# Fourier mode mix: each product as four of 16 columns on the four column quarters, and one copy of 128 partitions per ky

## The diff under test

The spectrum's order of images in XS is turned from group-major to position-major, so that the eight images of one position lie side by side. Each product of 64 columns becomes four of 16 columns (two parts times eight images), one per image position; each has the same weights and writes its own 32 partitions of PSUM. One ky fills two banks of 128 partitions by 192 columns, and four ky are in flight instead of two. A ky is then copied by one instruction of 128 partitions by 384 elements, by ScalarE for even and by VectorE for odd ky. Counts of signals follow.

```diff
@@ -206,8 +206,8 @@
                     row, part = B // 2 * j + QB * g, slice(XY // 2 * r, XY // 2 * (r + 1))
                     sp.dma_start(y_img[row:row + QB, part], QO[h.start:h.start + QB, j, part]).then_inc(s_yout, 16)
 
-    MIXED = 2 * KY
-    OCOPIES = QB * KY
+    MIXED = KY
+    OCOPIES = KY // 2
     NDMA = 4 + 4 + 4 * QB + 4
 
     def keep_clock(pe, bank, n):
@@ -284,7 +284,7 @@
 
         src = ps[C * b:C * (b + 1), bank:bank + 3, 0:384].rearrange("p g (k m) -> p g k m", k=4)[:, :, :, 48 * c + 24 * h:48 * c + 24 * h + 24]
         r = 64 * h + 32 * c
-        dst = XS[r:r + 32].rearrange("p (g k) x s b -> p g k (x s) b", g=3)[:, :, :, :, QB * q + (b ^ 2 * (q % 2))]
+        dst = XS[r:r + 32].rearrange("p (g k) x s b -> p g k (x s) b", g=3)[:, :, :, :, NQ * (b ^ 2 * (q % 2)) + q]
         return op(dst, src)
 
     def act_copy(dst, src):
@@ -393,33 +393,30 @@
         pe.wait_ge(s_xd, 8 * NQ * (m + 1))
         keep_clock(pe, 0, 1)
         for k in range(KY):
-            for g in range(2):
-                if k >= 2:
-                    pe.wait_ge(s_od if g else s_oa, m * OCOPIES + 4 * (k - 1))
-                for j in range(6 * g, 6 * g + 6):
-                    for h in range(2):
-                        mm = pe.matmul(ps[0:C, 4 * (k % 2) + 2 * g + h, 64 * (j % 6):64 * (j % 6) + 64],
-                                       W[64 * h:64 * h + 64, k, j, :],
-                                       XS[64 * h:64 * h + 64, k, j].rearrange("p s b -> p (s b)"), start=True, stop=True)
-                mm.then_inc(s_mix, 1)
-
-    def o_copy(op, k, g, b):
-        bank = 4 * (k % 2) + 2 * g
-        src = ps[0:C, bank:bank + 2, 0:384].rearrange("p h (m q b) -> p h m q b", q=NQ, b=QB)[:, :, :, :, b]
-        dst = O[C * b:C * (b + 1), :, k // 2, 64 * (k % 2):64 * (k % 2) + HK].rearrange("p q (h g m) -> p g h m q", h=2, g=2)[:, g]
+            if k >= 4:
+                pe.wait_ge(s_od if k % 2 else s_oa, m * OCOPIES + k // 2 - 1)
+            for j in range(KX // 2):
+                for h in range(2):
+                    r = slice(64 * h, 64 * h + 64)
+                    for b in range(QB):
+                        mm = pe.matmul(ps[C * b:C * (b + 1), 2 * (k % 4) + h, 2 * NQ * j:2 * NQ * (j + 1)], W[r, k, j, :],
+                                       XS[r, k, j, :, NQ * b:NQ * (b + 1)], start=True, stop=True)
+            mm.then_inc(s_mix, 1)
+
+    def o_copy(op, k):
+        src = ps[:, 2 * (k % 4):2 * (k % 4) + 2, 0:KX * NQ].rearrange("p h (m q) -> p h m q", q=NQ)
+        dst = O[:, :, k // 2, 64 * (k % 2):64 * (k % 2) + HK].rearrange("p q (h m) -> p h m q", h=2)
         return op(dst, src)
 
     def act_mix(act, m):
-        for k in range(KY):
-            act.wait_ge(s_mix, m * MIXED + 2 * k + 1)
-            for b in range(QB):
-                o_copy(act_copy, k, 0, b).then_inc(s_oa, 1)
+        for k in range(0, KY, 2):
+            act.wait_ge(s_mix, m * MIXED + k + 1)
+            o_copy(act_copy, k).then_inc(s_oa, 1)
 
     def dve_mix(dve, m):
-        for k in range(KY):
-            dve.wait_ge(s_mix, m * MIXED + 2 * k + 2)
-            for b in range(QB):
-                o_copy(nc.vector.tensor_copy, k, 1, b).then_inc(s_od, 1)
+        for k in range(1, KY, 2):
+            dve.wait_ge(s_mix, m * MIXED + k + 1)
+            o_copy(nc.vector.tensor_copy, k).then_inc(s_od, 1)
```

## What the kernel has to compute

```python
def _fourier_layer(v, W1, W2):
    B, C, Sx, Sy = v.shape                      # 32, 32, 64, 64; M1 = M2 = 12
    x_ft = jnp.fft.rfft2(v)
    out1 = jnp.einsum('bixy,ioxy->boxy', x_ft[:, :, :M1, :M2], W1)
    out2 = jnp.einsum('bixy,ioxy->boxy', x_ft[:, :, -M1:, :M2], W2)
    out_ft = jnp.zeros((B, C, Sx, Sy // 2 + 1), jnp.complex64)
    out_ft = out_ft.at[:, :, :M1, :M2].set(out1)
    out_ft = out_ft.at[:, :, Sx - M1:, :M2].set(out2)
    return jnp.fft.irfft2(out_ft, s=(Sx, Sy))
...
for i in range(L):                              # L = 4
    x1 = _fourier_layer(v, W1, W2)
    x2 = jnp.einsum('bcxy,cd->bdxy', v, w_w[i]) + w_b[i][None, :, None, None]
    v = x1 + x2
    ...                                         # batch norm; relu but in the last layer
```

## The kernel as it stood

| | |
|---|---|
| time, median of 3 runs | 2646.31 us (2643.15 to 2651.16) |
| the profiled execution | 2643.97 us, span 2642.1 us |
| TensorE products, busy | 2032.6 us (77%), 28163 records |
| TensorE weight loads, busy | 1568.1 us (59%), 28163 records |
| VectorE, busy | 1558.7 us (59%), 3417 |
| ScalarE, busy | 1068.8 us (40%), 1902 |
| granted TensorE clock, mean | 0.861 |

### Profiler output for the unedited kernel

One profiled execution on the slowest core, in us unless ns is written; L12 is line 12 of the kernel. 1 busy time (PEld: TensorE's weight loads), 2 busy tenths in 40 slices (PEclk: granted clock), 3 DMA queues, 4 the chain that ended last, 5 costly groups with the idle time before them and its releaser, 6 DMA issues. The chain is left out here.

```text
span 2642.1 us, 63476 instructions
## 1 busy us (share of the span) xinstructions
PE 2032.6 (77%) x28163; PEld 1568.1 (59%) x28163; DVE 1558.7 (59%) x3417; ACT 1068.8 (40%) x1902; POOL 138.5 (5%) x83
## 2 busy tenths in 40 slices
PE   5489778987889877975886677766777777756997
PEld 3366656666665665634665465645666666655775
DVE  7456666666666666645555554454666666664454
ACT  6435665557545765432322323333221222222332
POOL 7100000000000000001000000000000000011000
PEclk8789888998889988997988889888887887775998
DMA  3200001000010000011000000000000000000001
GB/s 132 86 7 3 3 3 37 2 3 2 2 37 2 3 3 2 1 26 43 1 1 1 1 1 1 1 1 1 2 2 2 2 2 2 2 1 1 1 1 24
DMA packets 20796, 29.60 MB, mean 11 GB/s; under 512 B 16773, under 2 KB 18822, under 8 KB 19401
## 3 DMA queue, kind: packets, MB, share of 16 engines
q1 hardware_dynamic: 20524, 25.55, 3.3%
HBM read 23.45 MB, written 2.10 MB: 10 GB/s over the span
## 5 line engine op out<-in xcount | busy, mean ns | idle before, releaser
L575 ACT ACTIVATE fno_V<-ps,fno_wb_col 128x512 f32<-128x512 f32 x256 | 164.3, 687 | 211.1 <-DVE fno_XS L523 211.1
L523 DVE BATCH_NORM_STATS2 fno_XS<-ps 128x6 f32<-128x512 f32 x256 | 165.8, 690 | 132.3 <-PE ps L475 132.3
L323 DVE COPY fno_stage<-ps 128x512 f32<-128x512 f32 x200 | 137.8, 691 | 132.5 <-PE ps L230 127.7
L291 ACT ACTIVATE fno_XS<-ps 32x288 f32<-32x288 f32 x256 | 171.7, 671 | 43.9 <-PE ps L258 35.4
L288 DVE COPY fno_XS<-ps 32x288 f32<-32x288 f32 x256 | 172.0, 672 | 28.0 <-PE ps L258 17.9
L475 PEld LDWEIGHTS ps<-fno_iy,fno_XS 48*128 48x128 f32 x2048 | 124.2, 187 | 104.3 <-issue 104.3
L297 ACT ACTIVATE fno_V<-fno_V,fno_agg 128x512 f32<-128x512 f32 x192 | 148.3, 807 | 4.0 <-DVE fno_agg L559 2.6
L475 PE MATMUL ps<-fno_iy,fno_XS 48*128 48x128 f32 x2048 | 148.7, 285 | 0.0
L472 PE MATMUL ps<-fno_V,fno_conv 64*64 64x512 f32 x1024 | 140.2, 617 | 0.7
L230 PE MATMUL ps<-fno_ident,fno_V 128*128 128x128 f32 x768 | 134.6, 304 | 0.0
L241 PE MATMUL ps<-fno_fy,fno_stage 128*32 128x48 f32 x6400 | 117.3, 219 | 13.4 <-DVE fno_stage L323 7.2
(11 more groups left out here) (377 smaller groups left out, 4262.6 us busy)
## 6 DMA issues: line engine op xcount, KB each, us to landing
fno_W<-in_modes SPq DMA_DIRECT2D x4, 2304.0 KB, 9.0
fno_V<-in_zero SPq DMA_DIRECT2D x2, 2800.0 KB
out<-H SPq DMA_DIRECT2D x6, 256.0 KB, 4.7
H<-in_txt SPq DMA_DIRECT2D x4, 256.0 KB, 5.1
fno_V<-in_zero SPq DMA_DIRECT2D x2, 400.0 KB
fno_V<-in_grid SPq DMA_DIRECT2D x2, 336.0 KB
fno_XS<-in_x SPq DMA_DIRECT2D x1, 512.0 KB
fno_V<-in_lifts SPq DMA_DIRECT2D x1, 512.0 KB
```

What stands on the lines that cost most here:

```text
L291: return nc.scalar.activation(dst, src, ACT.Copy)
L323: nc.vector.tensor_copy(VB[t % 3].rearrange("p t n -> p (t n)"), ps[:, t % 3, :]).then_inc(s_vb, 1)
L523: nc.vector.bn_stats(stats[:, unit(p, s, e), :], ps[:, 4 + 2 * (s % 2) + e, :]).then_inc(s_st, 1)
L575: act.activation(V[:, 2 * p + e, 512 * s:512 * (s + 1)], ps[:, 4 + 2 * (s % 2) + e, :], ACT.Identity, bias=wb_col[:]).then_inc(s_vw, 1)
```

## A guess before measuring

The prediction took TensorE's pace to bound the changed mix: 2304 x 9 ns = 20.7 us, plus 1.5, is 22.2 us against 25.9, saving 3.7 us in three layers, 11 in all: 2635 us, between 2608 and 2685.

## Timing with the edit

The edit cost 4.9% of the run time.

The changed kernel takes 2779.6 us (median of 4 runs, 2777.83 to 2781.87) where the kernel before takes 2645.1 us beside it: a ratio of 1.0489, 95% interval 1.0467 to 1.0511. That is 134 us slower. The span of the profiled execution grew by 135.2 us, from 2642.1 to 2777.3 us.

The account below looks back on a forecast made before the run.

Parts of the forecast that it names:

- The copies were the limit before: Mix, layers 2 to 4: 48 ScalarE copies fill 24.45 of 25.9 us; six of 0.9 us take 5.4 us per engine.
- The pace of the products: Mix on TensorE: 9 ns for each 16-column record, so 2304 records take 20.7 us a layer.
- if the stream of instructions keeps up: Condition on TensorE's 9 ns a record in the mix: instructions arrive fast enough for 2304 records a layer.
- the strongest way to the other side: Mix's instruction packets cost 2 us each, 16 ns a pair: stage 38 us, kernel near 2684 us; slower had chance 0.32.
- the prediction's own sum: Layers 2 to 4: 2304 records a layer times the time per record, plus 1.5 us for last copy and signals, against 25.9.
- The likeliest case: Mix of layers 2 to 4 at 9 ns a record: 22.2 us against 25.9, kernel 2635 us; faster had chance 0.52.
- Layer 1 is free: Layer 1's mix: nothing can be gained, as the turn of O waits 26.92 us for the zero rows.

## Review

### Why the prediction was wrong

It forecast a time of 2635 us, 11 us faster, between 2608 and 2685, and 2779.6 us was measured.

**Main cause.** TensorE waits for its own instructions. The change makes four products of each one, so a layer's mix has 2304 records of load and product, 4608 instructions or 18 packets of 16 KB, where it had 4.5. Over the whole kernel 13824 instructions more came in 54 packets more, 256 each. While TensorE consumes them faster than they come, a packet with its 128 records arrives every 3.67 us. The second layer's mix is 2.2 us for 236 records at hand, a wait of 2.5 us, 16 periods of 3.67 us, and 1.4 us from the last 20 records to the turn of the results: 64.8 us, against 25.9 before. TensorE idled 153.5 us ahead of these products, released by nothing that the profile shows. Two runs tie the gaps to instructions. With one wait instruction more for every second product the kernel took 2861.08 us, and the gaps moved from every 128 records to every 114, which is again 256 instructions. With half of the products a burst of 128 records grew from 1.45 to 1.91 us, yet the period stayed at 3.45 to 3.73 us; the mix took 30.5 us, where 30 had been worked out beforehand from 3.65 us per packet. In the mixes of both, as in that of the changed kernel, TensorE's first record after a gap followed 1.2 to 1.6 us after a packet had landed.

The Trainium skill ("Runtime: NRT & Kernel Launch", section "Instruction fetch mechanics") says that instructions come in blocks of 256, fetched while the current block executes, at a cost "mostly hidden". The trace agrees on the 256, and a packet starts while a burst runs; its cost is not hidden here, where a burst of 128 records takes 1.45 us and the wait for the next 2.0 to 2.6 us. The measurement decides.

**The copies were the limit before: right.** The prediction said that 48 copies of 32 partitions per engine and layer bound the mix, and that six of 128x384 at an estimated 0.9 us would not. Before, TensorE waited 0.51 us for ScalarE's copies ahead of the last ky of the second layer, and about as long ahead of most others; the new copies took 0.80 to 0.85 us, and VectorE and ScalarE then waited for TensorE. With the new copies and only a quarter of the products, as many records as before, the mix took 16.6 us instead of 25.9 and the kernel 0.9892 times its time (0.9846 to 0.9938), some 30 us less. That kernel also does less product work, so what the copies alone give with all products is not shown. Between it and the changed kernel, which has the same copies, lie 164 us.

**The pace of the products: nearly right.** The prediction took 9 ns a record from bursts of another stage, where 64 records took 0.75 us. The changed kernel ran its first 236 loads in 2.09 us at a granted clock of 1.00, 8.9 ns each, and inside the later bursts 128 loads in 1.34 to 1.37 us at 0.50, 10.5 ns each. Without gaps I estimate 24 us for 2304 of the latter, so even then there was little to win. With all products as short ones on one quarter, in the old order and with the old copies, the records take 30.1 ns at the same granted clock of 0.50. That pace on four quarters, 10.5 ns against 30.1, agrees with the Trainium skill ("TensorE: Matmul & The Clock Gate", section "Part 3: Packing small matmuls — row/col tiling"), which has small products in different column groups run at the same time.

**The step that failed: "if the stream of instructions keeps up".** The prediction's forecast of 2635 us let TensorE run all 2304 records of a layer at 9 ns, on the condition that the stream of instructions keeps up, and it did not. The prediction named this stream as the strongest way to the other side, but priced a packet at 2 us, made up from 1.1 us of transfer and a guess, and so came to 2684 us, which set the upper end of its range. A packet costs 3.67 us: in the second layer's mix it starts on average 1.18 us after the first record of the burst before, takes 1.09 us, and 1.40 us more pass until TensorE's next record. That is 28.7 ns a record instead of 16. With 28.7 ns in the prediction's own sum three layers lose 125 us instead of 37, and the kernel ends near 2771 us. The likeliest case was also the wrong one: the burst from which the pace was taken has 64 records, half a packet, so it could say nothing of a stream of 18 packets. The kernel before never asked for more than a stream can give over a long stretch: its mix took 25.9 us for 4.5 packets, 5.8 us each.

**Layer 1 is free: wrong by the same term.** The prediction saw that the turn after the first layer's mix waits for a transfer of zero rows, longer than for the mix, and left the layer out. That slack was 26.9 us: in both kernels the first product starts at 85.9 us, and the zero rows let the turn begin 49.9 us later. The changed mix takes 64.6 us to its turn, which moved from 135.77 to 150.50 us, 14.7 us of the loss. The other three layers lost 38.9, 39.5 and 40.0 us, which makes 133.1 of the 135.2 us by which the profiled span grew.

**The clock was not the cause.** During the changed mix the granted clock was 0.50 for most of the time, 1.2 GHz, where it was 1.00 before. But the period did not follow it. Two bursts of 128 records that ran wholly at 1.00 took 1.29 us, and the next one came 3.73 and 3.75 us after their start, though the clock fell only during the wait between; the bursts at 0.50 took about 1.45 us, and the next came after 3.45 to 4.03 us. In the first waits of layers 2 and 3 the clock was still 1.00; a packet took 1.0 us there, and TensorE's next record came 1.4 and 1.3 us after it had landed, as at 0.50.

### What to carry to other kernels

Cutting an instruction into several small ones has a price that no busy time shows: count the instructions that an engine consumes in a stage, divide by 256, and compare the time per packet with what the trace shows a packet to cost (3.67 us for TensorE here, 28.7 ns for a pair of load and product). A pace read from a burst holds only for what is already fetched, 160 to 236 records at the start of the four mixes here; for a longer stream look for a stretch of several packets. Idle time put down to "issue" at equal counts of records is the sign of it.

### What was unexpected of the hardware

- The transfer of a packet is the smaller part of its price: about 1.1 of 3.67 us. Little is there ahead: the four mixes started with 160 to 236 records at hand, less than two packets. A longer burst didn't lengthen the period: a packet started 1.04 to 1.17 us after a burst's first record in nearly all periods of the second mix, whether the burst took 1.45 us or, with half of the products, 1.91 us.
- A TensorE without any idle time can keep the lower clock: with all products of 16 columns on one quarter, each stretch of 4.00 us from 440 to 500 us was busy for 4.00 us, and the granted clock stayed at 0.50. It had fallen in the stretch that holds this mix's one gap, 0.97 us after a burst of 236 records at 1.00. The records went from 19.7 ns (236 loads in 4.64 us) to 30.1 ns (2068 in 62.19 us).
